# New order tables for the two software-pipelined loops, and the first loop's looped passes written out

**Profile.** The page is one execution under the profiler, slowest core; times in us unless marked ns, Lnnn a source line. Parts: engine busy times, 40 slices in busy tenths (PEclk is TensorE's granted clock), DMA queues, the critical chain, the costliest instruction groups (busy, mean ns, idle before and its releaser), DMA issues. The chain is left out here.

```text
span 1976.3 us, 41723 instructions
## 1 busy us (share of the span) xinstructions
PE 1705.0 (86%) x11862; PEld 1204.6 (61%) x11862; DVE 1274.2 (64%) x3589; ACT 1038.9 (53%) x2455; POOL 418.9 (21%) x663
## 2 busy tenths in 40 slices
PE   5688999989899998998999857688999888999995
PEld 4466666667667666766766633455666566666663
DVE  3266776767777677787877744446667556565663
ACT  1245555555555545555554524355566566666662
POOL 6512121121212213121121201211111111211111
PEclk9799999999999999999999967689999899999998
DMA  3512222231322223223222233224444344444441
GB/s 130 157 28 66 77 65 69 66 91 42 76 76 60 67 69 86 56 68 86 52 70 77 75 113 95 55 66 114 118 103 109 93 114 115 108 122 105 107 106 43
DMA packets 171754, 167.74 MB, mean 85 GB/s; under 512 B 33532, under 2 KB 142456, under 8 KB 171640
## 3 DMA queue, kind: packets, MB, share of 16 engines
q1 hardware_dynamic: 158664, 137.28, 26.3%
q0 software_dynamic: 9952, 25.54, 5.5%
q10 hardware_dynamic: 3024, 3.50, 0.5%
HBM read 95.59 MB, written 61.45 MB: 79 GB/s over the span
## 5 line engine op out<-in xcount | busy, mean ns | idle before, releaser
L1122 ACT ACTIVATE prob<-sps 128x324 f32<-128x324 f32 (+1 forms) x1392 | 562.9, 440 | 391.3 <-PE sps L1595 310.0
L1406 DVE TENSOR_REDUCE mxh<-mps 108x1 f32<-108x324 f32 x1152 | 513.4, 486 | 230.6 <-PE mps L1635 228.5
L1635 PE MATMUL mps<-kpack,qpack 96*108 96x324 bf16 x1728 | 394.2, 295 | 46.9 <-PEq L140 18.3
L1595 PE MATMUL sps<-qpack,kpack 128*128 128x324 bf16 (+1 forms) x1344 | 375.1, 317 | 50.8 <-ACT prob L1122 25.0
L1635 PEld LDWEIGHTS mps<-kpack,qpack 96*108 96x108 bf16 x1728 | 211.3, 130 | 166.9 <-issue 58.3
L1616 PE MATMUL aps<-prob,v 128*32 128x324 f32 x2688 | 266.1, 461 | 2.2 <-PEq L140 0.8
L1595 PEld LDWEIGHTS sps<-qpack,kpack 128*128 128x128 bf16 (+1 forms) x1344 | 146.6, 114 | 170.0 <-ACT prob L1122 94.9
L905 POOL DMA_DIRECT2D att_d<-av x128 | 68.4, 539 | 524.8 <-ACT av L1136 496.9
L1548 PE MATMUL lin<-yT,w_all 128*128 128x324 f32 x720 | 153.9, 355 | 22.2 <-ACT g L1002 15.7
L1406 DVE TENSOR_REDUCE mxs<-mps 108x2 f32<-108x392 f32 x288 | 160.5, 557 | 14.6 <-PE mps L1635 11.0
L1548 PEld LDWEIGHTS lin<-yT,w_all 128*128 128x128 f32 x720 | 122.2, 211 | 44.8 <-issue 34.7
(11 more groups left out here) (185 smaller groups left out, 2546.9 us busy)
## 6 DMA issues: line engine op xcount, KB each, us to landing
qpack<-scr_q SPq DMA_DIRECT2D x96, 243.0 KB, 3.3
kpack<-scr_k SPq DMA_DIRECT2D x96, 121.5 KB, 3.4
scr_q<-piece SPq DMA_DIRECT2D x32, 243.0 KB, 2.9
scr_k<-piece SPq DMA_DIRECT2D x32, 243.0 KB, 3.5
kpack<-scr_k SPq DMA_DIRECT2D x96, 81.0 KB, 3.2
att_d<-av POOLq DMA_DIRECT2D x128, 60.8 KB, 2.6
bc<-rec_d SPq DMA_DIRECT2D x96, 81.0 KB
scr_q<-piece SPq DMA_DIRECT2D x32, 162.0 KB, 2.9
```

What stands on the lines that cost most here:

```text
L1122: nc.scalar.activation(prob[0:rows, slot, :], sps[0:rows, n % 2, 0:N], ACT.Exp, scale=SCALE).then_inc(att.exped.sem, 1)
L1406: nc.vector.tensor_reduce(dst, src, AX.X, ALU.max, negate=True).then_inc(att.mps.free["dve"].sem, 1)
L1595: mm(sps[0:rows, n % 2, 0:N], kpack[:, 4 * q + hd, k * att.rows:k * att.rows + rows], qpack[:, 4 * q + hd, :], start=True, stop=True).then ...
L1635: done = mm(bank[0:P, s * SC:s * SC + k1 - k0], qpack[0:6 * D, 4 * q + hd, t * P:(t + 1) * P], kpack[0:6 * D, 4 * q + hd, k0:k1], start=Tr ...
```

**Starting point.**

- time, median of 3: 1978.01 us (1974.9 to 1978.78)
- profiled execution: 1978.07 us, span 1976.3 us
- TensorE matmul busy: 1705.0 us (86%), 11862 matmuls
- TensorE weight load busy: 1204.6 us (61%)
- VectorE busy: 1274.2 us (64%)
- ScalarE busy: 1038.9 us (53%)
- GpSimd busy: 418.9 us (21%)
- mean granted TensorE clock: 0.95

**Reference program.**

```python
h = concat(patches(x) @ tok_W.T, txt)
h = h + circular_attention(_layernorm(h))            # 12 heads: softmax over tokens of x W_A, rolled, times x W_V, projected
h = h + gelu(_layernorm(h) @ in_weight.T + in_bias) @ out_weight
h = h + attention_with_shared_tokens(_layernorm(h))  # 12 heads of 16, keys and values of 324 own + 196 shared tokens
h = h + experts(_layernorm(h))                       # 4 nested experts choose 162 tokens each; MLP of 768 and attention of 12 heads
...
def experts(x):
    gate, idx = top_k(swapaxes(softmax(x @ w_router.T), 1, 2), N // 2)
    ...
    x_mlp, x_qkv = h[..., :768], h[..., 768:]
    attn = softmax(q @ k.T * scale); x_attn = attn @ v
    o = concat(gelu(x_mlp), x_attn)[chosen] @ w2.T + b2
    return x + combine(gate, o)
```

**Patch.** Both tables are rewritten: the same words, with the same offsets, in another order. The hardware loop over passes 1 to 8 of the first loop becomes a Python loop, which writes each pass out as instructions of its own; the second loop's hardware loop stays.

```diff
--- before.py
+++ after.py
@@ -38,19 +38,19 @@
 
 
 ORDER_1 = (
-    "ln2_1 a m",
-    "s v_0.0 shared s m s v_0.1 m s m",
-    "s m ln2_3 v_1.0 m m s recip s m a s s t2_0",
-    "t2_1 m s p s a m m m s hid0 norm den hid1 spread0 m hid2 hid3 hid4 hid5 m m s proj4_0.0 m proj4_0.1 m proj4_1 s m out_0.0 s ln4_0 ln4_1 s out_0.1 out_0.2 out_0.3 spread1 r a ln4_2 p hab out_1.0 ln4_3 pack2 out_1.1",
-    "s p a",
-    "p t4_0 m s m m s t4_1 s m tok.0 ln3_0 tok.1 s hc m ln3_1 m a m s s m log",
-    "ln3_3 t5_0 exp prob m s s a t5_1",
-    "m t3_0 todram t3_1 m ln1_0 s s m m qk0 qk1 s m qk2 s a s ln1_1 m hx s",
-    "m s m",
-    "m s a prt s ln1_3 r p a a t1_0 t1_1 zv val_0.0",
-    "zs s s val_0.1 s val_1 p s m m pack0 m s zt m s m s m dft_0.0 s m xload s m m dft_0.1 m m dft_1.0 s m m m dft_1.1 m s s a of m s m s a m",
-    "pack1 s s a",
-    "inv_0.0 inv_0.1 inv_1.0 inv_1.1 r a s",
+    "m ln2_1 s shared s m a",
+    "s m v_0.0 s s v_0.1 m m",
+    "s ln2_3 v_1.0 m m recip s a m s t2_0 s",
+    "m t2_1 a s m m s p m s norm hid0 den hid1 m m spread0 m hid2 hid3 hid4 hid5 m s proj4_0.0 proj4_0.1 spread1 proj4_1 m s m out_0.0 ln4_0 s ln4_1 p s out_0.1 p hab p out_0.2 out_0.3 a ln4_2 r s out_1.0 ln4_3 pack2 out_1.1",
+    "a",
+    "s t4_0 s m m s t4_1 m m s tok.0 m ln3_0 ln3_1 s m s tok.1 m m log",
+    "ln3_3 hc t5_0 s exp m s prob a m t5_1 s",
+    "t3_0 t3_1 s m ln1_0 a s m s qk0 qk1 m s s qk2 m ln1_1 m todram prt",
+    "m s hx m a",
+    "m a s a s r ln1_3 t1_0 p t1_1 zv xload a val_0.0 s s",
+    "zs s p val_0.1 s val_1 s m m m zt m s m s m dft_0.0 s m s m m dft_0.1 m m dft_1.0 s pack0 m m m dft_1.1 m s s a s a of s m s a m s",
+    "m s",
+    "inv_0.0 inv_0.1 inv_1.0 pack1 inv_1.1 r a",
     "proj_0.0 p",
     "proj_0.1 proj_1 ln2_0",
 )
@@ -60,15 +60,15 @@
          "tok": 2, "ln1": 2, "t1": 2, "zv": 2, "val": 2, "zs": 2, "zt": 2, "dft": 2, "of": 2, "inv": 2,
          "proj": 2, "ln2_0": 2, "ln2": 1, "xload": 3}
 ORDER_2 = (
-    "a m m m v_0.0 s m den m s m pack2 v_0.1 m m s scale0 v_1.0 m scale1",
-    "spread0 s m s m m s s qk0 s spread1 s recip p p qk1 r a s s todram qk2",
+    "m a m m m s v_0.0 den pack2 m m m s v_0.1 m m s scale0 v_1.0 m scale1",
+    "m spread0 s m s recip s s p qk0 s s qk1 r a spread1 qk2 s s",
     "a s",
-    "m m m s s m out_0.0 yload s m p m m s a s s p norm m m m out_0.1",
-    "out_0.2 m s m out_0.3 s s pack0 a",
-    "r out_1.0 s out_1.1 s s a",
-    "fin_0.0 s s m a s s p m",
-    "fin_0.1 s p s p a m s s m fin_1.0 s m p s m m s hold end hid0 hid1 pack1 m m m s tload hid2 m m",
-    "a hid3 r hid4 hid5 p",
+    "m m m todram s s m s s m m s out_0.0 p yload m a m norm m p m p out_0.1 s",
+    "m s out_0.2 s m out_0.3 s s a",
+    "r out_1.0 s p s a a s s pack0 out_1.1",
+    "s s fin_0.0",
+    "s s p fin_0.1 m s m s m fin_1.0 pack1 s m hold m end s hid0 hid1 s m m s m p hid2 m m m a",
+    "m a hid3 r hid4 p hid5 tload p",
 )
 OFF_2 = {"den": -1, "recip": -1, "spread": -1, "norm": -1, "fin": -1, "end": -1, "v": 0, "out": 0, "pack2": 0,
          "tload": 0, "hold": -1, "yload": 2, "scale": 1, "qk": 1, "hid": 1, "todram": 1, "pack0": 1, "pack1": 1}
@@ -493,7 +493,7 @@
             for i in range(-2, 1):
                 run(i)
                 after.get(i, nothing)()
-            with eng.Fori(1, PICKED[0][0]) as i:
+            for i in range(1, PICKED[0][0]):
                 run(i)
             after.get(PICKED[0][0] - 1, nothing)()
             for i in range(PICKED[0][0], B - 1):
```

**Predicted.** The prediction took TensorE to bound the kernel: 1978 us, less 20 us in the first loop and 3 us in the second, plus 4 us for fetching instructions, is 1959, rounded to 1960 us, between 1932 and 1990 us.

**Effect.** Change in run time: +3.0%.

The changed kernel takes 2031.11 us (median of 4 runs, 2025.09 to 2049.06) against 1976.45 us before (4 runs): a ratio of 1.0299, with a 95% interval of 1.0226 to 1.0372. The profiled execution took 2034.53 us, its span is 2032.7 us.

A forecast was written before the change was run, and what follows sets the result against it.

The forecast's parts named there:

- TensorE bounds the kernel, and only its idle time can move: Both loops: TensorE's work unchanged, so its busy time stands; idle is 5.4 us a first-loop pass, 3.9 us a second-loop pass.
- A quarter of the first loop's idle time goes, 1.4 us a pass: First loop: attention products placed in TensorE's short waits remove 1.4 of 5.4 us idle a pass, 20 us over about 15 passes.
- The second loop gains 0.2 us a pass: Second loop: of 3.9 us idle a pass, largely waits for the exponentials, 0.2 us goes, 3 us in all.
- The exchange of one set of waits for another: Second loop: the new tables swap waits where exponentials and transfers are already close, costing 1 us a pass over 16 passes.
- the strongest way to the slower side: Both loops: sequencer stalls 22 us and second-loop waits 16 us against 20 us gained, giving 1996 us; slower by over 0.2%: chance 0.22.
- Writing the passes out costs 4 us: First loop's looped passes: writing them out gains little and needs more instructions fetched, adding 4 us.
- The feared stalls in the sequencer: Longer written-out code: TensorE waits for its own sequencer, as once for 11.1 us where the loops meet; two stalls, 22 us.
- The comparison of looped passes (68.6 us) with written-out ones (69.7 us): First loop: a written-out pass takes 69.7 us against 68.6 us looped, taken as a sign that writing out gains little.

**Why the prediction was wrong.**

It forecast 1960 us, and the kernel takes 2031 us, 3.0% slower than before (ratio 1.0299, 1.0226 to 1.0372).

**The main cause is the first loop's table: it lets TensorE stop behind VectorE at two places of each pass, and the granted clock falls behind these stops.** With that table alone the kernel took 2010.9 us against 1981.7 us for the kernel before, timed beside it. With the whole change, but VectorE's reciprocal of the denominators two maxima earlier and GpSimd's addition of 1.40 us moved to another place of the pass, it took 1976.2 us against 1969.6 us (on another chip, where the kernel before is faster): the first loop's thirteen passes fell from 947.0 to 893.5 us, below the 906.9 us of the kernel before. The second loop's table costs the rest: with its old form put back in that mended kernel as well, it took 1962.3 us, 13.9 us less, and 0.4% less than the kernel before.

- *TensorE bounds the kernel, and only its idle time can move.* The first half held. The second was the step that failed most: about 26 of the 40 us lost in the first loop lie in the eight passes in which the clock fell, 21 us of them as busy time. TensorE's busy time rose by 39 us over the kernel with not one product more. The trace of before had the level at 1.00 in every pass of the first loop, and the prediction took it as given.
- *A quarter of the first loop's idle time goes, 1.4 us a pass.* The mechanism was right, and its size nearly: with the two places mended, in a kernel with two more steps moved, a pass takes 68.7 us where it took 69.8 us, 1.0 us less (13 us over thirteen passes), and the waits for the gelu had fallen from 8.7 to 1.9 us already in the kernel as changed. What was missed are the waits that the table makes. In the old table three maxima products follow the multiplication by the reciprocals, in the new one four, and the ring has three accumulator banks for them. The reciprocals go to memory and come back broadcast, which takes 8.1 to 10 us, VectorE stands in front of it, and TensorE stops for 1.30 to 3.27 us; with the reciprocal two maxima earlier no such stop was over 0.64 us, and the thirteen passes took 28.7 us less. Both tables were in the diff, and VectorE's wait of 4.5 us a pass stood in the trace of before as idle time of an engine off the path. The prediction looked only at the waits of TensorE.
- *The short wait at the end of a pass.* Not foreseen: GpSimd's addition fell on a small VectorE subtraction, 1.31 us instead of 0.17 us, right ahead of the transpose for which TensorE waits. Moving the addition took another 24.8 us out of the first loop (918.3 to 893.5 us).
- *The second loop gains 0.2 us a pass.* Wrong in sign: it loses 1.0 us a pass (42.0 against 41.0 us). The exchange of one set of waits for another, 1 us a pass, was named as the strongest way to the slower side, and happened: in 500 us the wait for the exponentials grew from 20.0 to 29.2 us, and that for the row of maxima from 5.8 to 14.1 us. (The idle time taken there as 3.9 us a pass is 3.8 us: 35 of 374 us, at 41.0 us a pass.)
- *Writing the passes out costs 4 us.* Alone it gave a ratio of 1.0003 (0.9974 to 1.0032), 5 us less to 6 us more, so no cost was measured and 4 us are not excluded. The feared stalls in the sequencer did not grow with it (TensorE's waits for its sequencer came to 49 us in all, against 61 us before). Whether it lengthens the stops of the new table is open: with the first loop's table alone the thirteen passes took 938.1 us, with the whole change 947.0 us. The comparison of looped passes (68.6 us) with written-out ones (69.7 us) was mismeasured too: the window began 8 us after the first load, and by TensorE's own product a looped pass takes 69.8 us.

**What to carry to other kernels.**

When an order table of a full pipeline is rewritten, read what each word has behind it in the order of every engine, not only the waits of the engine that bounds: count the products that need a bank between an engine's wait for memory and the next thing the bound engine needs, against the banks of the ring. An engine off the path with a wait of 4.5 us in each pass is a place where one more queued product stops the path. Where the bound engine runs at its full clock, price a new stop of 1 to 3 us not at its own length but look at what the granted clock does behind it, pass by pass; here eight passes lost 3.3 us each beyond the 1.1 us of all, and moving one reciprocal of 0.37 us gave back 29 us, 20 us of idle and 9 us of busy time.

**What the runs showed of the hardware.**

- The granted clock fell behind stops in an otherwise full stream: after 4 us with 1.26 us busy it was 0.56 and 0.59 for 8 us of full work, and then 1.00 again. In the thirteen passes it fell eight times with the change: five times at a single stop of 1.92 to 3.27 us, and three times at the end of a pass, where waits of 0.88, 0.52 and 0.78 us stand close together. At single stops of 1.30 to 1.60 us it stayed at 1.00, and so it did at the ends of the other passes with the same waits. With the first loop's table alone it fell once behind a single stop of 1.64 us and five times at the end of a pass. It fell in no pass before, at the ends of eight with only VectorE's reciprocal moved earlier, and in none with GpSimd's addition moved as well, although waits of 0.4 to 1.2 us still stood in that last kernel.
- A VectorE subtraction of 108x12 elements took 1.31 us instead of 0.17 us when a GpSimd addition of 108x576 elements had begun 0.11 us earlier, and ended with it. The same addition, started beside a VectorE reduction and statistics that read one input, lengthened neither (0.50 and 0.88 us).
- Eight passes of the program written out instead of looped raised the instruction packets from 59 and 55 to 85 and 75, and the time changed by a ratio of 1.0003 (0.9974 to 1.0032).
